# Splitting the inputs of a float32 channel mixing into float32r parts, one core of a Trainium2

## The chip, the core and the metric

The kernel runs on one NeuronCore of a Trainium2 chip. Its engines are TensorE (PE in the rows, with its weight loads shown apart as PEld), VectorE (DVE), ScalarE (ACT), GpSimd (POOL) and SyncE (SP, which only issues transfers here). Each runs its own list of instructions in order, and they meet at semaphores. The metric is device time in microseconds. Times below are microseconds from the start of the profiled span unless another unit is named.

## What is computed

```python
W = cond_weights[condition]                    # one 32 x 32 matrix for each of 128 batches
h = einsum('bct,bcd->bdt', x, W)               # x: (128, 32, 512); mixes the 32 channels
z = einsum('bsd,od->bso', h, W_ffn) + b        # 512 -> 512
u = einsum('bsd,edr->ebsr', h, A)              # 512 -> 8 experts x 16
m = einsum('ebsr,ero,e->bso', u, B, p_scores)  # back to 512
gamma = minimum(0.5 * norm(z) / (norm(m) + 1e-6), 1.0)
out = x + z + gamma * m
```

## The kernel before

The 128 batches of 32 channels are 4096 rows of 512 numbers. They are cut into 32 tiles of 128 rows (four batches), and the kernel takes two tiles, j = 0 and 1, in each of its 16 steps. Steps 0 and 1, a hardware loop over steps 2 to 13 in pairs, and steps 14 and 15 all run the same function `step`, written once for each engine. What is written first in that function runs first on that engine.

For each tile GpSimd gathers the rows of the mixing matrices that its four batches chose (`gather`, into `mix_row`, 128x32) and spreads them into a 128x128 block-diagonal matrix `mix` (`spread`, L226). `mix_channels` (L453) then makes the transposed mixed tile h: four chunks, in each of which a 128x128 piece of `x_sb` is the stationary operand and `mix` the moving one, in float32. These are 128 matmuls in the program, which leave 256 records in the trace, two for each.

The other products are already done in float32r parts. ScalarE copies h out of PSUM with a cast to float32r (`ht_hi`, L280), VectorE subtracts that from the exact value (`ht_lo`, L353), and each product is the sum of three passes hi·hi, hi·lo and lo·hi: z with 512 moving columns (L474 to L478, 12 passes a tile), u with 256 columns for both tiles together (L488 to L490, 12 passes a step), m with 512 columns (L501 to L503, 3 passes a tile). Each of these leaves one record for one matmul.

TensorE's order in step s is z(0), u, mixing of tile 0 of step s+1, z(1), m(0), mixing of tile 1 of step s+1, m(1). So the mixing works one step ahead. VectorE's order is: add the bias to z(0) (L401), `ut_lo` (L427), `ht_lo` of tile 0 of the next step, bias for z(1), the three small operations of gamma for tile 0 (L407, L410, L415) and its output (L421), `ht_lo` of tile 1 of the next step, gamma and output of tile 1. GpSimd adds the residual (L258), issues the gathers for two steps ahead behind the residual of tile 0, and spreads the matrices for the next step. `x_sb` has two buffers for each tile, `mix`, `mix_row`, `h_ps`, `z_ps` and `m_ps` one for each tile.

Before the first step, TensorE runs 15 bf16 matmuls on zeros while the first data come, and then the mixing of step 0. The weight matrix is split into parts there too (`split_w`, in ScalarE and VectorE), and a and b after it.

Of the kernel before, what the change touches and what calls it, by code (L numbers as in the profile page):

```python
# [5 lines left out]
F32 = mybir.dt.float32  # L6
# [12 lines left out]
def adaln_ffn(nc, x, cond, cond_w, w_t, bias, a_t, b_lora, p_scores, out):  # L19
# [26 lines left out]
    with ExitStack() as ctx:  # L46
# [30 lines left out]
        index_now = slots(sb, "index_now", TILES, [P, 1], I32)  # L77
        own_block = sb("own_block", [P, nbatch, chan])
        mix_row = slots(sb, "mix_row", TILES, [P, chan])
        mix = slots(sb, "mix", TILES, [P, nbatch, chan])  # L80

        x_sb = [slots(sb, f"x_sb{par}_", TILES, [P, feat]) for par in range(2)]

        ht_hi = sb("ht_hi", [P, K, TILES * P], F32R)
        ht_lo = sb("ht_lo", [P, K, TILES * P], F32R)
# [41 lines left out]
        b_lo_done = sem("b_lo_done")  # L127
        index_done = slots(sem, "index_done", TILES)

        mix_done = slots(sem, "mix_done", TILES)  # L130
        h_done = slots(sem, "h_done", TILES)
        ht_hi_done = slots(sem, "ht_hi_done", TILES)
# [71 lines left out]
        @block.gpsimd  # L204
        def _(pool):
            nc.gpsimd.iota(part_col[:, :], pattern=[[0, 1]], base=0, channel_multiplier=1).then_inc(part_done, 1)


            def take_index(s, j):

                nc.gpsimd.tensor_copy(index_now[j][:, :], mix_index[:, bass.ds(s * TILES + j, 1)])\
                    .then_inc(index_done[j], 1)

            def gather(j, index=None):
                index = index_now[j][:, 0:1] if index is None else index
                nc.gpsimd.indirect_dma_start(  # L216
                    out=mix_row[j][:, :], out_offset=None, in_=mix_rows,
                    in_offset=bass.IndirectOffsetOnAxis(ap=index, axis=0),
                ).then_inc(mix_row_in[j], 16)

            def spread(s, j):

                pool.wait_ge(mix_row_in[j], 16 * s + 16)

                wait_freed(pool, h_done[j], s)
                nc.gpsimd.tensor_tensor(mix[j][:, :, :], own_block[:, :, :],  # L226
                                        mix_row[j][:, :].unsqueeze(1).to_broadcast([P, nbatch, chan]),
                                        ALU.mult).then_inc(mix_done[j], 1)

            pool.wait_ge(mix_index_done, 1)  # L230
            for j in range(TILES):
                gather(j, mix_index[:, j:j + 1])
            pool.wait_ge(block_set, nbatch)
            for j in range(TILES):
                spread(0, j)
                take_index(1, j)
            for j in range(TILES):
                pool.wait_ge(mix_done[j], 1)
                pool.wait_ge(index_done[j], 1)
                gather(j)  # L240

            def step(s, pair, par, has_next, has_after_next):
                for j in range(TILES):
                    if has_next:
                        spread(s + 1, j)
                    if has_after_next:
                        take_index(s + 2, j)
                if has_after_next:
                    for j in range(TILES):

                        pool.wait_ge(mix_done[j], s + 2)
                        pool.wait_ge(index_done[j], s + 2)
                for j in range(TILES):
                    pool.wait_ge(z_biased[j], s + 1)

                    wait_freed(pool, out_done[j], s)
                    pool.wait_ge(x_in[par][j], 16 * pair + 16)
                    nc.gpsimd.tensor_tensor(resid[j][:, :], z_sb[j][:, :], x_sb[par][j][:, :], ALU.add)\  # L258
                        .then_inc(resid_done[j], 1)
                    if has_after_next and j == 0:  # L260
                        for i in range(TILES):
                            gather(i)

            pairs(pool, step)

        @block.scalar
        def _(act):
# [5 lines left out]
            def split_w(k):  # L273
                act.wait_ge(w_in[k], 16)
                nc.scalar.copy(w_hi[:, k, :], w_raw[:, k, :]).then_inc(w_hi_done, 1)

            def split_ht(j, s):

                act.wait_ge(h_done[j], s + 1)
                nc.scalar.copy(ht_hi[:, :, j * P:(j + 1) * P], h_ps[j][:, :, :]).then_inc(ht_hi_done[j], 1)  # L280
# [5 lines left out]
            for k in range(K // 2, K):  # L286
# [2 lines left out]
            act.dma_start(a_raw[:, :, :], a_t.rearrange("(k p) r -> p k r", p=P)).then_inc(a_in, 16)  # L289
            act.dma_start(bias_all[:, :], bias.rearrange("(a o) -> a o", a=1).to_broadcast([P, O]))\  # L290
                .then_inc(bias_in, 16)
            for k in range(2, K - 1):
                split_w(k)
            split_ht(0, 0)
            split_w(K - 1)
            split_ht(1, 0)
            act.wait_ge(a_in, 16)
            nc.scalar.copy(a_hi[:, :, :], a_raw[:, :, :]).then_inc(a_hi_done, 1)
            act.wait_ge(b_scaled_done, 1)
            nc.scalar.copy(b_hi[:, :], b_scaled[:, :]).then_inc(b_hi_done, 1)  # L300

            def step(s, pair, par, has_next, has_after_next):
                def square_z(j):
                    act.wait_ge(z_biased[j], s + 1)

                    wait_freed(act, out_done[j], s)
                    nc.scalar.activation(z_squares[j][:, :], z_sb[j][:, :], ACT.Square,  # L307
                                         accum_out=sumsq[j][:, 0:1]).then_inc(z_squared[j], 1)

                def square_m(j):  # L310
                    act.wait_ge(m_done[j], s + 1)
                    nc.scalar.activation(m_squares[j][:, :], m_ps[j][:, :], ACT.Square,  # L312
                                         accum_out=sumsq[j][:, 1:2]).then_inc(m_squared[j], 1)

                def norm_z(j):
                    act.wait_ge(z_squared[j], s + 1)
                    nc.scalar.activation(z_norm[j][:, :], sumsq[j][:, 0:1], ACT.Sqrt, scale=CLAMP * CLAMP)\
                        .then_inc(z_norm_done[j], 1)

                def norm_m(j):  # L320
                    act.wait_ge(m_squared[j], s + 1)
                    nc.scalar.activation(m_norm[j][:, :], sumsq[j][:, 1:2], ACT.Sqrt)\  # L322
                        .then_inc(m_norm_done[j], 1)

                square_z(0)
                act.wait_ge(u_done, s + 1)
                nc.scalar.copy(ut_hi[:, :], u_ps[:, :]).then_inc(ut_hi_done, 1)  # L327
                norm_z(0)
                if has_next:
                    split_ht(0, s + 1)  # L330
                    square_z(1)
                    square_m(0)
                    norm_z(1)
                    norm_m(0)
                    split_ht(1, s + 1)
                    square_m(1)
                    norm_m(1)
                else:

                    for j in range(TILES):  # L340
                        square_m(j)
                        norm_m(j)
                    square_z(1)
                    norm_z(1)
# [2 lines left out]

        @block.vector
        def _(dve):
            def split_ht(j, s):  # L350
                dve.wait_ge(ht_hi_done[j], s + 1)
                at = slice(j * P, (j + 1) * P)
                nc.vector.tensor_tensor(ht_lo[:, :, at], h_ps[j][:, :, :], ht_hi[:, :, at].bitcast(F32),  # L353
                                        ALU.subtract).then_inc(ht_lo_done[j], 1)
# [20 lines left out]
                nc.vector.tensor_tensor(w_lo[:, k, :], w_raw[:, k, :], w_hi[:, k, :].bitcast(F32),  # L375
                                        ALU.subtract).then_inc(w_lo_done, 1)

            for k in range(K - 1):
                split_w(k)
            split_ht(0, 0)  # L380
            split_w(K - 1)
            split_ht(1, 0)
            dve.wait_ge(a_hi_done, 1)
            nc.vector.tensor_tensor(a_lo[:, :, :], a_raw[:, :, :], a_hi[:, :, :].bitcast(F32),
                                    ALU.subtract).then_inc(a_lo_done, 1)
# [4 lines left out]
            dve.wait_ge(b_hi_done, 1)  # L390
            nc.vector.tensor_tensor(b_lo[:, :], b_scaled[:, :], b_hi[:, :].bitcast(F32), ALU.subtract)\
                .then_inc(b_lo_done, 1)
            dve.wait_ge(bias_in, 16)

            def step(s, pair, par, has_next, has_after_next):
                def add_bias(j):
                    dve.wait_ge(z_done[j], s + 1)

# [13 lines left out]
                def output(j):  # L412
# [9 lines left out]
                                                   scalar=gam[j][:, 2:3], in1=resid[j][:, :],  # L422
                                                   op0=ALU.mult, op1=ALU.add).then_inc(out_done[j], 1)

                add_bias(0)
                dve.wait_ge(ut_hi_done, s + 1)
                nc.vector.tensor_tensor(ut_lo[:, :], u_ps[:, :], ut_hi[:, :].bitcast(F32), ALU.subtract)\  # L427
                    .then_inc(ut_lo_done, 1)
                if has_next:
                    split_ht(0, s + 1)  # L430
                    add_bias(1)
# [15 lines left out]
        def _(pe):  # L447
            def mix_channels(j, s, pair, par):

                pe.wait_ge(x_in[par][j], 16 * pair + 16)  # L450
                pe.wait_ge(mix_done[j], s + 1)
                for k in range(K):
                    last = nc.tensor.matmul(h_ps[j][:, k, :], x_sb[par][j][:, k * P:(k + 1) * P],  # L453
                                            mix[j][:, :, :], start=True, stop=True)
                last.then_inc(h_done[j], 1)


# [92 lines left out]
```

## Time and profile before

| | |
|---|---|
| device time, median of 3 runs | 188.45 us (187.32 to 189.8) |
| span of the profiled execution, first to last instruction | 185.5 us |
| VectorE busy | 93.9 us (51%) |
| ScalarE busy | 75.1 us (41%) |
| GpSimd busy | 91.0 us (49%) |
| 16 DMA engines | 104 GB/s mean; the largest queue 27.4% of their time |

The span lies 2.95 us under the median of the runs, which is the time around the first and the last instruction together with what varies from run to run. Busy matmul records overlap one another, since each is shown from its issue to the modelled end of its drain; the distance from one start to the next is the time that a matmul costs in a row of them. In a stream of matmuls the mixing's records are merged into one line of the timeline.

### The profile page before, as it was taken

Reading aid. Unit: us, or ns where it says so; the run is one execution under the profiler, and the core shown is the slowest. Engines: PE = TensorE matmul, PEld = TensorE weight load, DVE = VectorE, ACT = ScalarE, POOL = GpSimd, SP = SyncE. Lnnn points to the kernel's source line nnn. Section 1 sums busy time; section 2 is a strip of 40 time slices with the busy share of each in tenths; the row PEclk is TensorE's granted clock in tenths of the full one; section 3 lists DMA queues with packets and bytes.
Section 4 is the critical chain, followed back from the end, with each engine's and each line's share of the span. In section 5 each row is a group of like instructions: output and inputs, shape, how many; then the busy total and the mean of one; then the engine's idle time right before and its main releaser. Section 6 shows DMA issues by size and latency. Waiting matters only on the chain.

```text
span 185.5 us, 3292 instructions
## 1 busy us (share of the span) xinstructions
PE 171.0 (92%) x943; PEld 145.0 (78%) x943; DVE 93.9 (51%) x226; ACT 75.1 (41%) x247; POOL 91.0 (49%) x131
## 2 busy tenths in 40 slices
PE   7509999999999999999999999999999999999970
PEld 1108988888898989888888989898888889898840
DVE  1412637364563737383645637373736455373733
ACT  2303433353636343333536363433335363634331
POOL 0316472746547282727465473828274654622202
PEclk9965999999999999999999999999999999999995
DMA  1871014332332414333432224242333213240302
GB/s 59 300 235 53 4 64 117 117 117 97 85 117 65 168 64 159 75 113 117 115 108 70 113 79 155 64 160 73 113 117 116 111 66 117 63 167 0 115 1 113
DMA packets 11918, 19.28 MB, mean 104 GB/s; under 512 B 1800, under 2 KB 2952, under 8 KB 11912
## 3 DMA queue, kind: packets, MB, share of 16 engines
q1 hardware_dynamic: 9640, 17.11, 27.4%
q10 hardware_dynamic: 1248, 1.57, 2.6%
q0 software_dynamic: 1024, 0.53, 1.2%
q8 instruction: 3, 0.05, 0.1%
q14 instruction: 3, 0.02, 0.0%
HBM read 10.81 MB, written 8.39 MB: 104 GB/s over the span
## 4 chain that ended last, share of the span: by engine, by line
PE 83%; DMA 6%; issue 5%; DVE 1%; POOL 1%; POOLq 1%; ACT 1%; DVEq 0%
PE h_ps L453 16%; PE z_ps L474 15%; PE z_ps L478 15%; PE z_ps L476 15%; PE u_ps L490 4%; PE u_ps L488 4%; PE u_ps L489 4%; PE m_ps L501 4%; PE m_ps L502 3%; PE m_ps L503 3%; DMA mix_row<-in_cond_w,mix_index 3%; DMA cond_all<-in_cond 3%; POOLq L46 1%; POOL resid L258 1%; DVE out_sb L421 0%
## 5 line engine op out<-in xcount | busy, mean ns | idle before, releaser
L258 POOL TENSOR_TENSOR resid<-z_sb,x_sb 128x512 f32<-128x512 f32 x32 | 41.0, 1283 | 71.4 <-DVE z_sb L401 71.4
L307 ACT ACTIVATE z_squares<-z_sb 128x512 f32<-128x512 f32 x32 | 20.2, 630 | 89.3 <-DVE z_sb L401 89.3
L474 PE MATMUL z_ps<-w_hi,ht_hi 128*128 128x512 f32 x128 | 51.9, 405 | 0.0
L478 PE MATMUL z_ps<-w_hi,ht_lo 128*128 128x512 f32 x128 | 50.6, 395 | 0.0
L476 PE MATMUL z_ps<-w_lo,ht_hi 128*128 128x512 f32 x128 | 50.6, 395 | 0.0
L453 PE MATMUL h_ps<-mix,x_sb 128*128 128x128 f32 x256 | 35.2, 284 | 7.2 <-POOL mix L226 7.2
L453 PEld LDWEIGHTS h_ps<-mix,x_sb 128*128 128x128 f32 x256 | 33.9, 200 | 8.7 <-issue 7.5
L401 DVE TENSOR_TENSOR z_sb<-z_ps,bias_all 128x512 f32<-128x512 f32 x32 | 22.0, 688 | 21.9 <-PE z_ps L478 21.9
L216 POOL DMA_INDIRECT mix_row<-in_cond_w,index_now x30 | 29.6, 986 | 6.8 <-issue 5.7
L478 PEld LDWEIGHTS z_ps<-w_hi,ht_lo 128*128 128x128 f32 x128 | 24.1, 188 | 5.7
L476 PEld LDWEIGHTS z_ps<-w_lo,ht_hi 128*128 128x128 f32 x128 | 24.2, 189 | 4.9
L474 PEld LDWEIGHTS z_ps<-w_hi,ht_hi 128*128 128x128 f32 x128 | 24.1, 189 | 4.9
L353 DVE TENSOR_TENSOR ht_lo<-h_ps,ht_hi 128x512 fp32r<-128x512 f32 x32 | 22.0, 686 | 9.4 <-ACT ht_hi L280 9.4
L421 DVE SCALAR_TENSOR_TENSOR out_sb<-m_ps,gam,resid 128x512 f32<-128x512 f32 x32 | 24.0, 751 | 2.4 <-POOL resid L258 0.2
L280 ACT CAST ht_hi<-h_ps 128x512 fp32r<-128x512 f32 x32 | 18.4, 574 | 7.2 <-PE h_ps L453 7.2
L312 ACT ACTIVATE m_squares<-m_ps 128x512 f32<-128x512 f32 x32 | 18.9, 589 | 1.9 <-PE m_ps L503 1.9
L407 DVE TENSOR_SCALAR gam<-m_norm 128x1 f32<-128x1 f32 x32 | 4.8, 149 | 26.9 <-ACT m_norm L322 26.9
L490 PE MATMUL u_ps<-ht_hi,a_lo 128*128 128x256 f32 x64 | 18.1, 283 | 0.0
L489 PE MATMUL u_ps<-ht_lo,a_hi 128*128 128x256 f32 x64 | 18.1, 283 | 0.0
L488 PE MATMUL u_ps<-ht_hi,a_hi 128*128 128x256 f32 x64 | 18.1, 283 | 0.0
L226 POOL TENSOR_TENSOR mix<-own_block,mix_row 128x128 f32<-128x128 f32 x32 | 14.9, 467 | 5.8 <-DMA mix_row<-in_cond_w,mix_index 4.9
L427 DVE TENSOR_TENSOR ut_lo<-u_ps,ut_hi 128x256 fp32r<-128x256 f32 x16 | 6.8, 424 | 16.8 <-ACT ut_hi L327 16.8
(38 smaller groups left out, 163.4 us busy)
## 6 DMA issues: line engine op xcount, KB each, us to landing
x_sb<-in_x SPq DMA_DIRECT2D x32, 256.0 KB, 2.7
out<-out_sb SPq DMA_DIRECT2D x32, 256.0 KB, 2.0
w_raw<-in_w_t ACTq DMA_DIRECT2D x4, 256.0 KB, 4.3
mix_row<-in_cond_w,index_now POOLq DMA_INDIRECT x30, 2.5
a_raw<-in_a_t ACTq DMA_DIRECT2D x1, 256.0 KB, 5.0
bias_all<-in_bias ACTq DMA_DIRECT2D x1, 256.0 KB, 6.6
b_raw<-in_b_lora SPq DMA_DIRECT2D x1, 256.0 KB, 6.2
cond_all<-in_cond SPq DMA_DIRECT2D x1, 64.0 KB, 5.1
```

What stands on the lines that cost most here:

```text
L216: nc.gpsimd.indirect_dma_start(out=mix_row[j][:, :], out_offset=None, in_=mix_rows, in_offset=bass.IndirectOffsetOnAxis(ap=index, axis=0), ...
L258: nc.gpsimd.tensor_tensor(resid[j][:, :], z_sb[j][:, :], x_sb[par][j][:, :], ALU.add)\
L353: nc.vector.tensor_tensor(ht_lo[:, :, at], h_ps[j][:, :, :], ht_hi[:, :, at].bitcast(F32), ALU.subtract).then_inc(ht_lo_done[j], 1)
L401: nc.vector.tensor_tensor(z_sb[j][:, :], z_ps[j][:, :], bias_all[:, :], ALU.add)\
L421: nc.vector.scalar_tensor_tensor(out=out_sb[j][:, :], in0=m_ps[j][:, :], scalar=gam[j][:, 2:3], in1=resid[j][:, :], op0=ALU.mult, op1=ALU. ...
L453: last = nc.tensor.matmul(h_ps[j][:, k, :], x_sb[par][j][:, k * P:(k + 1) * P], mix[j][:, :, :], start=True, stop=True)
L474: nc.tensor.matmul(z_ps[j][:, :], ht_hi[:, k, rows_j], w_hi[:, k, :], start=(k == 0), stop=False)
L476: nc.tensor.matmul(z_ps[j][:, :], ht_hi[:, k, rows_j], w_lo[:, k, :], start=False, stop=False)
L478: last = nc.tensor.matmul(z_ps[j][:, :], ht_lo[:, k, rows_j], w_hi[:, k, :], start=False, stop=(k == K - 1))
L488: nc.tensor.matmul(u_ps[:, :], a_hi[:, k, :], ht_hi[:, k, :], start=(k == 0), stop=False)
L489: nc.tensor.matmul(u_ps[:, :], a_hi[:, k, :], ht_lo[:, k, :], start=False, stop=False)
L490: last = nc.tensor.matmul(u_ps[:, :], a_lo[:, k, :], ht_hi[:, k, :], start=False, stop=(k == K - 1))
```

## The change

x is split as the other operands are: ScalarE casts the tile (`x_hi`), VectorE subtracts (`x_lo`). The gathered rows of the mixing matrices are split likewise into `mix_parts`, and GpSimd spreads both parts, so two 128x128 operations stand for one. The mixing of a chunk is three float32r matmuls of 128 columns. In each step from step 1 on, the splits for step s+1 stand at the head of ScalarE's and VectorE's lists, except that of x's tile 1, which stands behind `ut_hi` and `ut_lo`. The splits for steps 0 and 1 stand before the first step. `mix_channels` now waits for `x_lo` and for both spreads, and `spread` waits for VectorE's part of the matrix where it waited for the gather.

```diff
 # GpSimd
             def spread(s, j):
-                pool.wait_ge(mix_row_in[j], 16 * s + 16)
+                pool.wait_ge(mix_lo_done[j], s + 1)
                 wait_freed(pool, h_done[j], s)
-                nc.gpsimd.tensor_tensor(mix[j][:, :, :], own_block[:, :, :],
-                                        mix_row[j][:, :].unsqueeze(1).to_broadcast([P, nbatch, chan]),
-                                        ALU.mult).then_inc(mix_done[j], 1)
+                for part in range(2):
+                    nc.gpsimd.tensor_tensor(mix[j][:, part, :, :], own_block[:, :, :],
+                                            mix_parts[j][:, part, :].bitcast(F32).unsqueeze(1)
+                                            .to_broadcast([P, nbatch, chan]),
+                                            ALU.mult).then_inc(mix_done[j], 1)
 # ScalarE
+            def split_x(j, s, pair, par):
+                act.wait_ge(x_in[par][j], 16 * pair + 16)
+                wait_freed(act, h_done[j], s)
+                nc.scalar.copy(x_hi[j][:, :], x_sb[par][j][:, :]).then_inc(x_hi_done[j], 1)
+            def split_mix(j, s):
+                act.wait_ge(mix_row_in[j], 16 * s + 16)
+                wait_freed(act, mix_done[j], 2 * s)
+                nc.scalar.copy(mix_parts[j][:, 0, :], mix_row[j][:, :]).then_inc(mix_hi_done[j], 1)
...
-            for k in range(2, K - 1):
+            for k in range(2, K):
                 split_w(k)
-            split_ht(0, 0)
-            split_w(K - 1)
-            split_ht(1, 0)
+            for j in range(TILES):
+                split_x(j, 0, 0, 0)
+            for j in range(TILES):
+                split_mix(j, 0)
+            for j in range(TILES):
+                split_ht(j, 0)
...
+                if has_next and not first:
+                    split_x(0, s + 1, pair + par, 1 - par)
+                    for j in range(TILES):
+                        split_mix(j, s + 1)
                 square_z(0)
                 act.wait_ge(u_done, s + 1)
                 nc.scalar.copy(ut_hi[:, :], u_ps[:, :]).then_inc(ut_hi_done, 1)
+                if has_next and not first:
+                    split_x(1, s + 1, pair + par, 1 - par)
 # VectorE
+            def split_x(j, s, par):
+                dve.wait_ge(x_hi_done[j], s + 1)
+                nc.vector.tensor_tensor(x_lo[j][:, :], x_sb[par][j][:, :], x_hi[j][:, :].bitcast(F32),
+                                        ALU.subtract).then_inc(x_lo_done[j], 1)
+            def split_mix(j, s):
+                dve.wait_ge(mix_hi_done[j], s + 1)
+                nc.vector.tensor_tensor(mix_parts[j][:, 1, :], mix_row[j][:, :],
+                                        mix_parts[j][:, 0, :].bitcast(F32), ALU.subtract)\
+                    .then_inc(mix_lo_done[j], 1)
...
+            for j in range(TILES):
+                split_x(j, 1, 1)
+                split_mix(j, 1)
             dve.wait_ge(bias_in, 16)
...
+                if has_next and not first:
+                    split_x(0, s + 1, 1 - par)
+                    for j in range(TILES):
+                        split_mix(j, s + 1)
                 add_bias(0)
                 dve.wait_ge(ut_hi_done, s + 1)
                 nc.vector.tensor_tensor(ut_lo[:, :], u_ps[:, :], ut_hi[:, :].bitcast(F32), ALU.subtract)\
                     .then_inc(ut_lo_done, 1)
+                if has_next and not first:
+                    split_x(1, s + 1, 1 - par)
 # TensorE
             def mix_channels(j, s, pair, par):
-                pe.wait_ge(x_in[par][j], 16 * pair + 16)
-                pe.wait_ge(mix_done[j], s + 1)
+                pe.wait_ge(x_lo_done[j], s + 1)
+                pe.wait_ge(mix_done[j], 2 * s + 2)
                 for k in range(K):
-                    last = nc.tensor.matmul(h_ps[j][:, k, :], x_sb[par][j][:, k * P:(k + 1) * P],
-                                            mix[j][:, :, :], start=True, stop=True)
+                    at = slice(k * P, (k + 1) * P)
+                    nc.tensor.matmul(h_ps[j][:, k, :], x_hi[j][:, at], mix[j][:, 0, :, :], start=True, stop=False)
+                    nc.tensor.matmul(h_ps[j][:, k, :], x_hi[j][:, at], mix[j][:, 1, :, :], start=False, stop=False)
+                    last = nc.tensor.matmul(h_ps[j][:, k, :], x_lo[j][:, at], mix[j][:, 0, :, :],
+                                            start=False, stop=True)
                 last.then_inc(h_done[j], 1)
```

The prologue of VectorE changes as ScalarE's does, and ScalarE's splits for step 1 stand behind `b_hi` as VectorE's stand behind `b_lo`.

On VectorE, where one step passes into the next inside the loop, the program of before has these rows; L415 and L421 finish tile 1 of step s-1 (`gam` is gamma, `out_sb` the output tile), and L401 adds the bias to z(0) of step s:

```order
L415 TENSOR_SCALAR gam<-gam,z_norm 128x1
L421 SCALAR_TENSOR_TENSOR out_sb<-m_ps,gam,resid 128x512
L401 TENSOR_TENSOR z_sb<-z_ps,bias_all 128x512
L427 TENSOR_TENSOR ut_lo<-u_ps,ut_hi 128x256
```

The changed program has at the same place:

```order
L469 TENSOR_SCALAR gam<-gam,z_norm 128x1
L475 SCALAR_TENSOR_TENSOR out_sb<-m_ps,gam,resid 128x512
L386 REGISTER_ALU
L387 TENSOR_TENSOR x_lo<-x_sb_0,x_hi 128x512
L392 TENSOR_TENSOR mix_parts<-mix_row,mix_parts 128x32 x2
L455 TENSOR_TENSOR z_sb<-z_ps,bias_all 128x512
L485 TENSOR_TENSOR ut_lo<-u_ps,ut_hi 128x256
L387 TENSOR_TENSOR x_lo<-x_sb_1,x_hi 128x512
```

Three subtractions for step s+1 now stand between the output of tile 1 of step s-1 and the bias of z(0), and a fourth behind `ut_lo`.

On GpSimd, the rows of before between the residual of tile 1 of one step and that of tile 0 of the next, for steps 1 and 2:

```order
L258 TENSOR_TENSOR resid<-z_sb,x_sb_1 128x512
L226 TENSOR_TENSOR mix<-own_block,mix_row 128x128
L211 COPY index_now<-mix_index 128x1
L226 TENSOR_TENSOR mix<-own_block,mix_row 128x128
L211 COPY index_now<-mix_index 128x1
L258 TENSOR_TENSOR resid<-z_sb,x_sb_0 128x512
```

and of the changed program:

```order
L267 TENSOR_TENSOR resid<-z_sb,x_sb_1 128x512
L234 TENSOR_TENSOR mix<-own_block,mix_parts 128x128 x2
L218 COPY index_now<-mix_index 128x1
L234 TENSOR_TENSOR mix<-own_block,mix_parts 128x128 x2
L218 COPY index_now<-mix_index 128x1
L267 TENSOR_TENSOR resid<-z_sb,x_sb_0 128x512
```

Each tile's matrix takes two operations, and both read `mix_parts`, which VectorE finishes, where the one of before read `mix_row`, which the gather filled.

## Rows read from the trace of the kernel before

**Rows 1.** The page: busy time of each engine, share of the span, instructions
```profile
PE 171.0 (92%) x943; PEld 145.0 (78%) x943; DVE 93.9 (51%) x226; ACT 75.1 (41%) x247; POOL 91.0 (49%) x131
```
**Rows 2.** Who TensorE waited for: total us, times, longest
```profile
PE h_ps L453 <- POOL mix L226: 7.2, 1, 7.2
```
**Rows 3.** Timeline of TensorE, one step: start, duration, line; [idle before]
```profile
66.60 0.41 PE L501 MATMUL m_ps<-b_hi,ut_hi 128*128 128x512 f32 x1
...
67.30 1.05 PE L453 MATMUL h_ps<-mix,x_sb 128*128 128x128 f32 x8
68.11 0.48 PE L501 MATMUL m_ps<-b_hi,ut_hi 128*128 128x512 f32 x1
68.43 0.39 PE L502 MATMUL m_ps<-b_lo,ut_hi 128*128 128x512 f32 x1
...
68.89 0.39 PE L474 MATMUL z_ps<-w_hi,ht_hi 128*128 128x512 f32 x1
...
71.69 0.28 PE L488 MATMUL u_ps<-ht_hi,a_hi 128*128 128x256 f32 x1
...
73.12 1.05 PE L453 MATMUL h_ps<-mix,x_sb 128*128 128x128 f32 x8
73.93 0.48 PE L474 MATMUL z_ps<-w_hi,ht_hi 128*128 128x512 f32 x1
74.24 0.39 PE L476 MATMUL z_ps<-w_lo,ht_hi 128*128 128x512 f32 x1
```
**Rows 4.** Timeline of TensorE's weight loads, the same step
```profile
73.90 0.19 PEld L474 LDWEIGHTS z_ps<-w_hi,ht_hi 128*128 128x128 f32 x1
74.01 0.19 PEld L476 LDWEIGHTS z_ps<-w_lo,ht_hi 128*128 128x128 f32 x1
```
**Rows 5.** Timeline of VectorE across the same step
```profile
66.80 0.69 DVE L401 TENSOR_TENSOR z_sb<-z_ps,bias_all 128x512 f32<-128x512 f32 x1 [1.39 <-PE z_ps L478]
69.09 0.15 DVE L407 TENSOR_SCALAR gam<-m_norm 128x1 f32<-128x1 f32 x1 [1.60 <-ACT m_norm L322]
...
71.86 0.75 DVE L421 SCALAR_TENSOR_TENSOR out_sb<-m_ps,gam,resid 128x512 f32<-128x512 f32 x1
72.53 0.68 DVE L401 TENSOR_TENSOR z_sb<-z_ps,bias_all 128x512 f32<-128x512 f32 x1
74.25 0.42 DVE L427 TENSOR_TENSOR ut_lo<-u_ps,ut_hi 128x256 fp32r<-128x256 f32 x1 [1.05 <-ACT ut_hi L327]
```
**Rows 6.** Timeline of ScalarE there: norm of m(1), and its next work
```profile
70.15 0.20 ACT L322 ACTIVATE m_norm<-sumsq 128x1 f32<-128x1 f32 x1
73.24 0.63 ACT L307 ACTIVATE z_squares<-z_sb 128x512 f32<-128x512 f32 x1 [2.88 <-DVE z_sb L401]
```
**Rows 7.** Timeline of GpSimd there
```profile
68.82 0.46 POOL L226 TENSOR_TENSOR mix<-own_block,mix_row 128x128 f32<-128x128 f32 x1
69.22 0.18 POOL L211 COPY index_now<-mix_index 128x1 int32 x1
```
**Rows 8.** Timeline of the start: first spreads, first mixing, z(0), `b_lo`, m(0)
```profile
13.74 0.45 POOL L226 TENSOR_TENSOR mix<-own_block,mix_row 128x128 f32<-128x128 f32 x1 [3.82 <-DMA mix_row<-in_cond_w,mix_index]
...
14.34 3.62 PE L453 MATMUL h_ps<-mix,x_sb 128*128 128x128 f32 x16 [7.18 <-POOL mix L226]
15.42 0.46 POOL L226 TENSOR_TENSOR mix<-own_block,mix_row 128x128 f32<-128x128 f32 x1 [1.09 <-DMA mix_row<-in_cond_w,mix_index]
...
17.84 0.47 PE L474 MATMUL z_ps<-w_hi,ht_hi 128*128 128x512 f32 x1
...
20.99 0.69 DVE L391 TENSOR_TENSOR b_lo<-b_scaled,b_hi 128x512 fp32r<-128x512 f32 x1 [0.69 <-ACT b_hi L300]
...
25.83 0.39 PE L501 MATMUL m_ps<-b_hi,ut_hi 128*128 128x512 f32 x1
```
**Rows 9.** Busy time of TensorE and its granted clock (PEclk) in two stretches
```profile
14.30:17.30 3.00, 2.96 (x14) 0.50 0.10 39
68.90:79.10 10.20, 10.20 (x60) 1.00 0.34 106
```

More of the change, by code:

```diff
@@ L79, in adaln_ffn @@
         mix_row = slots(sb, "mix_row", TILES, [P, chan])
-        mix = slots(sb, "mix", TILES, [P, nbatch, chan])
+        mix_parts = slots(sb, "mix_parts", TILES, [P, 2, chan], F32R)
+        mix = slots(sb, "mix", TILES, [P, 2, nbatch, chan], F32R)
         x_sb = [slots(sb, f"x_sb{par}_", TILES, [P, feat]) for par in range(2)]
+        x_hi = slots(sb, "x_hi", TILES, [P, feat], F32R)
+        x_lo = slots(sb, "x_lo", TILES, [P, feat], F32R)
         ht_hi = sb("ht_hi", [P, K, TILES * P], F32R)
@@ L128, in adaln_ffn @@
         index_done = slots(sem, "index_done", TILES)
+        mix_hi_done = slots(sem, "mix_hi_done", TILES)
+        mix_lo_done = slots(sem, "mix_lo_done", TILES)
+        x_hi_done = slots(sem, "x_hi_done", TILES)
+        x_lo_done = slots(sem, "x_lo_done", TILES)
         mix_done = slots(sem, "mix_done", TILES)
@@ L237, in _ @@
             for j in range(TILES):
-                pool.wait_ge(mix_done[j], 1)
+                pool.wait_ge(mix_lo_done[j], 1)
                 pool.wait_ge(index_done[j], 1)
@@ L249, in step @@
                     for j in range(TILES):
-                        pool.wait_ge(mix_done[j], s + 2)
+                        pool.wait_ge(mix_lo_done[j], s + 2)
                         pool.wait_ge(index_done[j], s + 2)
@@ L300, in _ @@
             nc.scalar.copy(b_hi[:, :], b_scaled[:, :]).then_inc(b_hi_done, 1)
+            for j in range(TILES):
+                split_x(j, 1, 0, 1)
+                split_mix(j, 1)
             def step(s, pair, par, has_next, has_after_next):
+                first = isinstance(s, int) and s == 0
                 def square_z(j):
@@ L376, in split_w @@
                                         ALU.subtract).then_inc(w_lo_done, 1)
-            for k in range(K - 1):
+            for k in range(K):
                 split_w(k)
-            split_ht(0, 0)
-            split_w(K - 1)
-            split_ht(1, 0)
+            for j in range(TILES):
+                split_x(j, 0, 0)
+            for j in range(TILES):
+                split_mix(j, 0)
+            for j in range(TILES):
+                split_ht(j, 0)
             dve.wait_ge(a_hi_done, 1)
@@ L392, in _ @@
                 .then_inc(b_lo_done, 1)
+            for j in range(TILES):
+                split_x(j, 1, 1)
+                split_mix(j, 1)
             dve.wait_ge(bias_in, 16)
             def step(s, pair, par, has_next, has_after_next):
+                first = isinstance(s, int) and s == 0
                 def add_bias(j):
@@ L423, in output @@
                                                    op0=ALU.mult, op1=ALU.add).then_inc(out_done[j], 1)
+                if has_next and not first:
+                    split_x(0, s + 1, 1 - par)
+                    for j in range(TILES):
+                        split_mix(j, s + 1)
                 add_bias(0)
```

## Prediction

> **What bounds the kernel now.** I read the page's busy times first. TensorE is busy 171.0 of 185.5 us, no other engine for much more than half [rows 1]. Matmul records overlap, so that alone proves little, and the list of waits decides: TensorE waited for another engine once during the products, 7.2 us before its first mixing [rows 2]. Its timeline then gives the step as a sum of starts. With H for the start of m(0), here 66.60: m(0) takes 0.70 (to 67.30), z 2.80 (68.89 to 71.69), u 1.43 (to 73.12), and m(1) 0.70 again [rows 3]. The mixing's line merges eight records. The z behind it starts its second matmul at 74.24, its first therefore at 74.24 - 0.232 = 74.01 (0.232 is a 512-column pass: 2.80 / 12), so the mixing takes 74.01 - 73.12 = 0.89 a tile, 0.111 a record. One step is 2 x (0.70 + 0.89 + 2.80) + 1.43 = 10.21, and 14 steps lie between m(0) of step 0 at 25.83 [rows 8] and that of step 14; the stretch of one step has no gap and the full clock [rows 9]. TensorE is the bound from the first product on.
>
> The next question is how much room the others have. VectorE adds the bias to z(1) at H + 0.20, idles for ScalarE's norm until H + 2.49, and is then busy in one piece through both outputs up to the bias of z(0) at 72.53, which is H + 5.93; z(0) had been complete from 71.69 [rows 5]. The next mixing starts at H + 6.52. That stretch of VectorE is tied to H, not to when z(0) ends. ScalarE is through with the norm of m(1) at 70.35 and idle until 73.24 [rows 6]. GpSimd spreads the next matrices at 68.82, H + 2.2, over 4 us before TensorE needs the first [rows 7].
>
> **TensorE's own work.** A chunk changes from one float32 matmul (two records, 2 x 0.111 = 0.222) to three float32r matmuls of 128 columns. The trace has none that narrow. Below, a row of them could cost its columns only: from 256 to 512 columns the spacing grows from 1.43 / 12 = 0.119 to 0.232, or 0.057 for 128 columns, which leaves 0.119 - 0.057 = 0.062. Above, it could cost what a float32 matmul of that width does, 0.222. Between them lies the weight load, which every pass makes. Where z follows a short wait, its two loads start 0.11 apart, 73.90 and 74.01 [rows 4], and the first z matmul is recorded 0.08 longer than its neighbours and streams from 74.01, 0.11 behind its load [rows 3, 4]. So a load holds the array for about 0.11 before columns can run. Under 256 or 512 columns that is hidden; under 0.057 of columns it isn't. I take 0.111, the mixing's own spacing with the same loads. A tile then takes 12 x 0.111 = 1.33, 0.44 more than before: where loads set the pace, fewer columns save nothing, and a chunk has three loads where it had two.
>
> **The new chain.** VectorE's x_lo(0) and mix_lo of step s+1 are queued behind the output of tile 1 of step s-1 and ahead of the bias of z(0). They cannot start before H + 5.93, when that bias started before. A 128x512 subtraction costs about 0.62 from start to start (0.69 with overlap), and one of 128x32 about 0.20 (0.42 for 128x256 and 0.69 for 128x512 give 0.001 for a column [rows 5]). mix_lo(0) is done at H + 6.75. GpSimd takes it up about 0.09 later (VectorE's bias at 66.80 + 0.69, GpSimd's residual at 67.58, so the handoff is small [rows 5]; I use that 0.09), and the spread is now two operations, 0.40 + 0.46 = 0.86 [rows 7]. It ends at H + 7.70. From a spread's end to the load of the mixing is 0.12 and to its first column another 0.11 (14.19 to 14.34 for the record [rows 8]; the load as above). TensorE can stream the mixing of tile 0 from H + 7.93.
>
> TensorE would be ready at H + 0.70 + 1.33 + 0.70 + 2.80 + 1.43 = H + 6.96. It waits 0.97. Behind the waiting mixing stand z(1) and the next m(0), thus the next H, so the delay comes round in each step and is not recovered. The period is 7.93 + 1.33 + 2.80 = 12.06, against 10.21: +1.85. That sum holds 12 passes, not 24, since the tile-1 mixing lies under the chain.
>
> **What is hidden.** ScalarE's casts for s+1 start when norm(1) is done, about H + 3.9, and end before H + 5.3; VectorE asks from H + 5.93. If ScalarE were late by more than 0.6, each further us would be a us a step. x and the gathered rows of step s+1 were asked for in step s-1, and must now be in at H + 3.9 rather than H + 6.5; x has 2.6 us less room. The second x split stands behind ut_lo and feeds the mixing of tile 1, which needs it 4 us later. ut_lo itself moves about 1 us (it is at 74.25 [rows 5]), with m(0) over 2 us behind it. GpSimd gains 0.9 us of work in a step with 3.6 us idle. These cost nothing. Nor do the stores: they follow outputs whose places don't move against H.
>
> **The start.** The first matrix arrives at 13.74 and the second at 15.42 [rows 8]. Cast, subtraction (0.20 each) and handoffs (0.1 each) add 0.6, the second spread 0.4, so the mixing starts about 15.3. The clock granted there is 0.50, the 1.2 GHz level, and TensorE had been idle 7.2 us; it stayed so for some 3.2 us of work, at 3.62 / 16 = 0.226 a record [rows 8, 9]. Taken so again: 14 passes to 18.5, ten more at 0.111, and z(0) starts at 19.6, +1.8. b_lo ended 3.84 after that start (21.68 - 17.84) and now ends at 23.5. The splits for step 1 are behind it, and x_lo, mix_lo, the spreads and handoffs (0.62 + 0.20 + 0.09 + 0.86 + 0.23) allow the mixing at 25.5, so m(0) of step 0 comes at 25.5 + 1.33 + 2.80 = 29.6, where it was at 25.83: +3.8.
>
> **The sum**, against the profiled span: start +3.8; 14 periods x 1.85 = +25.9; the last mixing +0.44; end unchanged. 185.5 + 30.1 = 215.6, and with 2.95 between span and median 218.6 us.
>
> **A rule beside this.** "TensorE: Matmul & The Clock Gate", section "Back-to-back issue gap", in the Trainium skill puts a sustained pair of load and matmul of 128 columns at about 81 ns. By it a tile's mixing would be 0.97, the period 11.70, and the time, estimated, some 6 us under my sum. The loads of the trace, 0.11 apart, speak for the slower pace in float32r.
>
> **Rivals.** (1) The load is hidden: a pass costs 0.062, a tile 0.75. The chain still sets the period, 7.93 + 0.75 + 2.80 = 11.48, +1.27 x 14 = 17.8; start about +2.2, last mixing -0.14: 205.4 span, 208.3 us. For it, loads do run under matmuls; against it, 0.11 between two of them. (2) A narrow float32r pass runs at float32's rate, 0.222: a tile takes 2.66, TensorE is ready at H + 8.29, after the chain, and is the bound at 13.75 a step: +3.54 x 14 = 49.6, last +1.8, start +7.9: 247.8 us. For it, no row shows full rate below 256 columns; against it, the program issues one matmul for each pass, as for z. (3) The loads set the pace but the chain is short enough, by 1 us or more: 2 x 0.44 x 14 = 12.3 + 3.8 + 0.4 = 205.0 us. Against it, each link is a row of now. (4) Not slower: TensorE remains the bound and passes cost only their columns. It has 12 x 0.062 = 0.75 for 0.89, wins 0.14 x 30 = 4.2 and loses 2.2 at the start: 186.5 us. It decides only under 0.074 a pass, and if the mixing could start at H + 6.38, 1.55 before what the chain allows.
>
> **The numbers.** Forecast 0.62; (1) 0.13; (2) 0.11; (3) 0.10; (4) 0.04. The forecast's own range comes from 0.107 to 0.119 a pass and 0.2 us either way in the chain: 214 to 224. Of 204 to 224, what is left out is (2), (4) and the forecast's edges. Two per cent, 3.8 us, is about what can be told from no change here: slower 0.95, same 0.04, faster 0.01.
>
> **What would show it.** The mixing's 12 records of a tile in 1.33 us. A wait of TensorE for GpSimd's spread, about 1 us, 14 times, and one of 1.5 to 2 in step 0; steps of 12.06. On VectorE, x_lo(0) directly behind the output of tile 1. If these waits are absent and the steps take 11.1, (3) holds; if they stand beside records 0.06 apart, (1). Wrong altogether if the clock falls in the 1 us waits (each us at half clock costs 0.5), or if x lands after ScalarE asks.

## The result and the profile after

| | before | after |
|---|---|---|
| device time, median | 187.91 us | 217.49 us |
| ratio, 95% interval | | 1.158 (1.154 to 1.163) |
| profiled span | 185.5 us | 215.3 us |

The forecast was 218.6 us, 1.1 too long. The span grew by 29.8 us, where the sum had 30.1; the other 0.8 us is the distance from span to median, taken as 2.95 and here 2.2 (217.49 - 215.3). On the page, TensorE's share of the span falls while its busy time and the number of its instructions rise:

```profile
PE 192.6 (89%) x1071; PEld 162.7 (76%) x1071; DVE 118.5 (55%) x290; ACT 99.9 (46%) x311; POOL 110.2 (51%) x163
...
PEclk9955799999999999999999999999999999999996
```

The list of waits of TensorE and its weight loads, total us, times, longest:

```profile
PE h_ps L514 <- POOL mix L234: 15.3, 15, 6.2
PEld h_ps L514 <- POOL mix L234: 10.3, 12, 1.2
```

Before, there was one such wait, ahead of the first mixing [rows 2]; 6.2 us of the new total are that one, and the other fourteen, 9.1 us together, are new. The timeline of TensorE in the step that answers to [rows 3]:

```profile
78.18 0.40 PE L564 MATMUL m_ps<-b_hi,ut_hi 128*128 128x512 f32 x1
...
85.01 0.28 PE L553 MATMUL u_ps<-ht_hi,a_lo 128*128 128x256 f32 x1
85.89 0.33 PE L514 MATMUL h_ps<-mix,x_hi 128*128 128x128 f32 x1 [0.61 <-POOL mix L234]
86.06 0.28 PE L515 MATMUL h_ps<-mix,x_hi 128*128 128x128 f32 x1
86.17 0.27 PE L516 MATMUL h_ps<-mix,x_lo 128*128 128x128 f32 x1
...
87.29 0.45 PE L537 MATMUL z_ps<-w_hi,ht_hi 128*128 128x512 f32 x1
87.57 0.39 PE L539 MATMUL z_ps<-w_lo,ht_hi 128*128 128x512 f32 x1
...
90.14 0.39 PE L564 MATMUL m_ps<-b_hi,ut_hi 128*128 128x512 f32 x1
```

H is again the start of m(0), here 78.18. From one m(0) to the next is 90.14 - 78.18 = 11.96 us, against 10.21 before. Narrow passes stand 0.11 apart (86.06, 86.17). Counted from 85.95, one such distance ahead of the second pass, to the first column of z at 87.57 - 0.23 = 87.34, the mixing of a tile takes 1.39 us. u ends its columns at 85.13, so TensorE stood still for 0.82 us. Over the whole loop, m(0) of step 0 stands at 29.94 and that of step 14 at 198.01, so a mean step is 12.0 us.

VectorE and GpSimd at the same place:

```profile
83.44 0.75 DVE L475 SCALAR_TENSOR_TENSOR out_sb<-m_ps,gam,resid 128x512 f32<-128x512 f32 x1
84.11 0.68 DVE L387 TENSOR_TENSOR x_lo<-x_sb,x_hi 128x512 fp32r<-128x512 f32 x1
84.71 0.29 DVE L392 TENSOR_TENSOR mix_parts<-mix_row,mix_parts 128x32 fp32r<-128x32 f32 x2
84.91 0.68 DVE L455 TENSOR_TENSOR z_sb<-z_ps,bias_all 128x512 f32<-128x512 f32 x1
```

```profile
84.97 0.87 POOL L234 TENSOR_TENSOR mix<-own_block,mix_parts 128x128 fp32r<-128x128 f32 x2 [4.23 <-DVE mix_parts L392]
...
87.23 1.78 POOL L267 TENSOR_TENSOR resid<-z_sb,x_sb 128x512 f32<-128x512 f32 x1 [0.31 <-issue]
```

This is the chain of the prediction: output of tile 1, x_lo at H + 5.93, mix_lo, two spreads, mixing. GpSimd had been idle 4.23 us before it.

### The profile page after: what moved, and what is told of

The parts are those of the page before. It is cut to its first block and busy times, and to the rows that moved or that the text cites. A ratio compares the mean times of both kernels' runs of the same rounds, so it can differ in the third digit from the quotient of the medians.

```text
span 215.3 us, 3786 instructions
## 1 busy us (share of the span) xinstructions
PE 192.6 (89%) x1071; PEld 162.7 (76%) x1071; DVE 118.5 (55%) x290; ACT 99.9 (46%) x311; POOL 110.2 (51%) x163
## 5 line engine op out<-in xcount | busy, mean ns | idle before, releaser
L234 POOL TENSOR_TENSOR mix<-own_block,mix_parts 128x128 fp32r<-128x128 f32 x64 | 28.1, 458 | 69.7 <-DVE mix_parts L392 69.7
L267 POOL TENSOR_TENSOR resid<-z_sb,x_sb 128x512 f32<-128x512 f32 x32 | 46.5, 1453 | 18.1 <-DVE z_sb L455 13.0
L539 PE MATMUL z_ps<-w_lo,ht_hi 128*128 128x512 f32 x128 | 51.4, 402 | 0.0
L541 PE MATMUL z_ps<-w_hi,ht_lo 128*128 128x512 f32 x128 | 51.2, 400 | 0.0
L514 PE MATMUL h_ps<-mix,x_hi 128*128 128x128 f32 x128 | 36.2, 282 | 15.5 <-POOL mix L234 15.3
L514 PEld LDWEIGHTS h_ps<-mix,x_hi 128*128 128x128 f32 x128 | 25.5, 199 | 19.7 <-POOL mix L234 10.3
L516 PE MATMUL h_ps<-mix,x_lo 128*128 128x128 f32 x128 | 36.3, 284 | 0.0
L515 PE MATMUL h_ps<-mix,x_hi 128*128 128x128 f32 x128 | 36.3, 283 | 0.0
L515 PEld LDWEIGHTS h_ps<-mix,x_hi 128*128 128x128 f32 x128 | 25.6, 200 | 0.7
L516 PEld LDWEIGHTS h_ps<-mix,x_lo 128*128 128x128 f32 x128 | 25.7, 201 | 0.0
L387 DVE TENSOR_TENSOR x_lo<-x_sb,x_hi 128x512 fp32r<-128x512 f32 x32 | 22.5, 706 | 1.3
L301 ACT CAST ht_hi<-h_ps 128x512 fp32r<-128x512 f32 x32 | 18.5, 579 | 8.4 <-PE h_ps L516 8.4
L290 ACT CAST x_hi<-x_sb 128x512 fp32r<-128x512 f32 x32 | 19.7, 620 | 1.0 <-issue 1.0
```

Source lines behind the costliest of these rows:

```text
L234: nc.gpsimd.tensor_tensor(mix[j][:, part, :, :], own_block[:, :, :], mix_parts[j][:, part, :].bitcast(F32).unsqueeze(1) .to_broadcast([P, ...
L387: nc.vector.tensor_tensor(x_lo[j][:, :], x_sb[par][j][:, :], x_hi[j][:, :].bitcast(F32), ALU.subtract).then_inc(x_lo_done[j], 1)
L514: nc.tensor.matmul(h_ps[j][:, k, :], x_hi[j][:, at], mix[j][:, 0, :, :], start=True, stop=False)
L515: nc.tensor.matmul(h_ps[j][:, k, :], x_hi[j][:, at], mix[j][:, 1, :, :], start=False, stop=False)
L516: last = nc.tensor.matmul(h_ps[j][:, k, :], x_lo[j][:, at], mix[j][:, 0, :, :], start=False, stop=True)
L539: nc.tensor.matmul(z_ps[j][:, :], ht_hi[:, k, rows_j], w_lo[:, k, :], start=False, stop=False)
```

## The experiments

**The chain alone (e4).** TensorE mixes in float32 as before; the splits, both spreads and TensorE's waits stay. Not shown: the first spread reads the unsplit rows, so that this mixing has its operand, and the gathers wait for the spreads.

```diff
-                    nc.tensor.matmul(h_ps[j][:, k, :], x_hi[j][:, at], mix[j][:, 0, :, :], start=True, stop=False)
-                    nc.tensor.matmul(h_ps[j][:, k, :], x_hi[j][:, at], mix[j][:, 1, :, :], start=False, stop=False)
-                    last = nc.tensor.matmul(h_ps[j][:, k, :], x_lo[j][:, at], mix[j][:, 0, :, :],
-                                            start=False, stop=True)
+                    last = nc.tensor.matmul(h_ps[j][:, k, :], x_sb[par][j][:, at], mix[j][:, 0, :, :],
+                                            start=True, stop=True)
```

> All splits, both spreads and all waits stay, but TensorE mixes with the one float32 matmul a chunk of before (x and the unsplit matrix); x_hi, x_lo and the low matrix are made and not used. This is the cost of the chain alone. Theory: mixing starts 7.76 us behind m(0) as now, then 0.89 + 2.80: a step of 11.45 us, 0.49 x 14 + 0.4 less than now: 210 us. If passes alone cost, it would be back at 188 to 190 us.

Measured 209.1 us, 1.110 (1.105 to 1.115) of before. With TensorE's own work back at what it was, 70 per cent of the loss are still there. The steps are 11.57 us long by the starts of the mixing:

```profile
81.89 1.16 PE L514 MATMUL h_ps<-mix,x_sb 128*128 128x128 f32 x8 [1.01 <-POOL mix L235]
...
93.46 1.16 PE L514 MATMUL h_ps<-mix,x_sb 128*128 128x128 f32 x8 [1.12 <-POOL mix L235]
```

Less work on TensorE only lengthens its wait, from 0.6 to 1.1 us as recorded.

**The passes alone (e2).** The splits for tile 0 and both matrices go ahead of gamma and output of tile 1, one step earlier, on VectorE as on ScalarE:

```diff
-                if has_next and not first:
-                    split_x(0, s + 1, 1 - par)
-                    for j in range(TILES):
-                        split_mix(j, s + 1)
                 add_bias(0)
...
                     split_ht(1, s + 1)
+                    if has_after_next:
+                        split_x(0, s + 2, par)
+                        for j in range(TILES):
+                            split_mix(j, s + 2)
                     recip_m(1)
                     output(1)
```

> The splits for x's tile 0 and both mixing matrices move from the head of a step to before gamma and output of tile 1 of the step before, on ScalarE and VectorE. Theory: the chain ends before TensorE is ready, the wait is gone, a step is bound by TensorE alone at 11.15 us, 0.8 x 14 = 11 us off 217.5: 206 us, and what is left against before (18 us) is the price of 12 passes of 0.111 for 8 records of 0.111 a tile plus the start. Rival (x or the gathered rows come too late for the earlier place): VectorE and its outputs are held up and the time is 210 us or more.

Measured 205.21 us, 1.089 (1.085 to 1.094). The waits of the loop are gone, and three are left, nearly all of it the first:

```profile
PE h_ps L514 <- POOL mix L234: 7.8, 3, 6.5
```

```profile
81.39 0.22 PE L514 MATMUL h_ps<-mix,x_hi 128*128 128x128 f32 x1
...
92.50 0.22 PE L514 MATMUL h_ps<-mix,x_hi 128*128 128x128 f32 x1
```

A step is 11.11 us, the sum of TensorE's work.

**Neither (e9).** The place of e2 with the float32 mixing of e4.

> e2 and e4 together: the splits and both spreads are all made, at the early place, but TensorE mixes with the float32 matmul of before; the parts are not used. Theory (the loss has two parts, the passes and the late chain, and the work of the splits itself is hidden): both are gone, a step takes 10.2 to 10.3 us, and what is left is the later start (2 to 3 us): 190 to 192 us. Rival (the added work on VectorE, GpSimd and their shared path slows the steps by itself): 195 us or more.

Measured 190.46 us, 1.015 (1.010 to 1.020). Steps take 90.13 - 79.91 = 10.22 us by m(0):

```profile
79.91 0.40 PE L562 MATMUL m_ps<-b_hi,ut_hi 128*128 128x512 f32 x1
...
90.13 0.40 PE L562 MATMUL m_ps<-b_hi,ut_hi 128*128 128x512 f32 x1
```

So at the early place the added work on VectorE, ScalarE and GpSimd costs nothing in the steps. By profiled spans, the loss of 29.8 us divides into 12.4 for the place of the splits (215.3 to 202.9), 14.2 for the passes (202.9 to 188.7) and 3.2 for the rest (188.7 to 185.5), of which 2.7 is the later m(0) of step 0. The two large shares depend on the order in which they are taken away. By e4 the passes go first and bring 8.9 (215.3 to 206.4), and the place then brings 17.7 (206.4 to 188.7): while TensorE waits for the chain, the passes of tile 1 lie under that wait and cost nothing, and only once the chain is out of the way does every pass count.

**What sets the pace of a pass (e3).**

Each pass becomes two of half the columns, each with a load of its own.

```diff
-                    nc.tensor.matmul(h_ps[j][:, k, :], x_hi[j][:, at], mix[j][:, 0, :, :], start=True, stop=False)
...
+                    for half in range(2):
+                        n = slice(half * nbatch // 2, (half + 1) * nbatch // 2)
+                        h_half = h_ps[j][:, k, half * P // 2:(half + 1) * P // 2]
+                        nc.tensor.matmul(h_half, x_hi[j][:, at], mix[j][:, 0, n, :], start=True, stop=False)
+                        nc.tensor.matmul(h_half, x_hi[j][:, at], mix[j][:, 1, n, :], start=False, stop=False)
+                        last = nc.tensor.matmul(h_half, x_lo[j][:, at], mix[j][:, 0, n, :],
+                                                start=False, stop=True)
```

> Each pass of 128 moving columns becomes two of 64, with the same stationary operand loaded for both; same result, same columns, twice the loads. Theory (the weight load sets the pace): a pass of 64 columns still takes 0.111 us, a tile's mixing 24 x 0.111 = 2.66 us, TensorE is ready after the chain and a step takes 13.75 us: about 247 us. Rival (float32r columns are slow in narrow passes, two cycles a column): 0.055 us a pass, a tile stays at 1.33 us, 217 to 218 us.

Measured 258.49 us, 1.372 (1.367 to 1.378): slower, as the weight load has it, but 11 us more than expected. The timeline of TensorE, with m(0) of three steps in a row, and of its loads:

```profile
93.89 0.39 PE L567 MATMUL m_ps<-b_hi,ut_hi 128*128 128x512 f32 x1
...
102.76 0.28 PE L518 MATMUL h_ps<-mix,x_hi 128*128 128x64 f32 x1
102.87 0.28 PE L519 MATMUL h_ps<-mix,x_lo 128*128 128x64 f32 x1
...
105.54 0.40 PE L544 MATMUL z_ps<-w_hi,ht_lo 128*128 128x512 f32 x1
105.77 0.60 PE L540 MATMUL z_ps<-w_hi,ht_hi 128*128 128x512 f32 x1
106.16 0.63 PE L542 MATMUL z_ps<-w_lo,ht_hi 128*128 128x512 f32 x1
106.59 0.63 PE L544 MATMUL z_ps<-w_hi,ht_lo 128*128 128x512 f32 x1
...
109.42 0.40 PE L567 MATMUL m_ps<-b_hi,ut_hi 128*128 128x512 f32 x1
...
123.47 0.40 PE L567 MATMUL m_ps<-b_hi,ut_hi 128*128 128x512 f32 x1
```

```profile
102.73 0.19 PEld L518 LDWEIGHTS h_ps<-mix,x_hi 128*128 128x128 f32 x1
102.84 0.19 PEld L519 LDWEIGHTS h_ps<-mix,x_lo 128*128 128x128 f32 x1
```

Half the columns, and the passes are still 0.11 apart, as are their loads. That excludes slow columns. The excess has three parts:

- Two of the fourteen steps lost the clock. In the one above, of 109.42 - 93.89 = 15.53 us, z's passes go from 0.23 to 0.43 apart, the 1.2 GHz level, for some 3 us, behind 24 narrow passes without a gap; the mean granted clock from 100 to 115 us was 0.89. The other step is that from 165.50 to 181.11. Together they cost 3.1 us.
- The other twelve have a granted clock of 1.00 and still take 14.02 us on average (the next one 123.47 - 109.42 = 14.05), 0.27 over the 13.75 of the expectation, 3.7 us in fourteen steps. The chain still ends last, by 0.12 us: u ends its columns at 102.19, the mixing of tile 0 streams from 102.31, and it takes 2.77 us, not 2.66.
- m(0) of step 0 stands at 37.77, where the sum had 25.83 + 7.9 = 33.7: 4.0 us. The granted clock was 0.50 from the first mixing to 27.2 and again from 34.2 to 37.4.

So the clock is a part of the excess and not all of it. Why it fell in two steps and held in twelve of the same work stays open. The changed kernel has 1.00 in all its steps.

**The type of the operands (e6).** e2 with bfloat16 for x_hi and x_lo, which are loaded, and for the matrices' parts, which move. It is less exact.

```diff
-        mix_parts = slots(sb, "mix_parts", TILES, [P, 2, chan], F32R)
-        mix = slots(sb, "mix", TILES, [P, 2, nbatch, chan], F32R)
+        mix_parts = slots(sb, "mix_parts", TILES, [P, 2, chan], BF16)
+        mix = slots(sb, "mix", TILES, [P, 2, nbatch, chan], BF16)
...
-        x_hi = slots(sb, "x_hi", TILES, [P, feat], F32R)
-        x_lo = slots(sb, "x_lo", TILES, [P, feat], F32R)
+        x_hi = slots(sb, "x_hi", TILES, [P, feat], BF16)
+        x_lo = slots(sb, "x_lo", TILES, [P, feat], BF16)
...
```

> The kernel of e2 with all parts of x and of the mixing matrices in bfloat16 in place of float32r: three passes of 128 columns in bf16, less exact. Theory (the load of four-byte weights sets 0.111 us a pass; the bf16 load of the warm-up was recorded at 0.10 against 0.19 us): a pass falls to 0.06 to 0.08 us, a tile's mixing to 0.75 to 0.97, and the time from 205 to 188 to 196 us. Rival (the issue of a matmul or any load sets 0.111 whatever the type): 205 us.

Measured 185.85 us, 0.991 (0.988 to 0.993) of before: a little faster, and better than the range expected. Passes, loads:

```profile
84.56 0.22 PE L516 MATMUL h_ps<-mix,x_hi 128*128 128x128 bf16 x1
84.61 0.22 PE L517 MATMUL h_ps<-mix,x_lo 128*128 128x128 bf16 x1
84.67 0.22 PE L515 MATMUL h_ps<-mix,x_hi 128*128 128x128 bf16 x1
84.73 0.22 PE L516 MATMUL h_ps<-mix,x_hi 128*128 128x128 bf16 x1
```

```profile
84.56 0.10 PEld L517 LDWEIGHTS h_ps<-mix,x_lo 128*128 128x128 bf16 x1
84.62 0.10 PEld L515 LDWEIGHTS h_ps<-mix,x_hi 128*128 128x128 bf16 x1
```

A pass is 0.056 us (84.56 to 84.73 for three), half of float32r's, with the same columns, the same number of loads and no wait in the loop in either. Counted to the first column of z as above (84.50 to 85.46 - 0.23), a tile takes 0.73 us, under the 0.89 of the float32 matmul. Both operands changed their type here. That the load is what got faster rests on two more readings: its own record falls from 0.19 to 0.10 us, and e3 shows that the moving columns do not set the pace.

**The order at the head of a step (e1).** The matrices' splits go ahead of x's, on VectorE as shown and on ScalarE alike.

```diff
                 if has_next and not first:
-                    split_x(0, s + 1, 1 - par)
                     for j in range(TILES):
                         split_mix(j, s + 1)
+                    split_x(0, s + 1, 1 - par)
```

> Only the order of three splits at the head of a step changes: the two of the mixing matrix ahead of x's, on ScalarE and VectorE. Theory (the mixing of tile 0 waits for a chain through VectorE's output of tile 1, its splits and GpSimd's two spreads): the spread starts 0.60 us earlier, TensorE's wait per step falls from 0.8 to about 0.2 us, and 14 steps take 8.4 us off 217.5: 209 us. Rival (TensorE waits for something else, x or a gather): no change, 217 us. Rival (narrow passes alone explain the loss and the wait costs nothing): 217 us.

Measured 215.25 us, 1.144 (1.137 to 1.151): a quarter of what the chain promised, and close to the rivals' figure. VectorE and GpSimd:

```profile
82.88 0.28 DVE L392 TENSOR_TENSOR mix_parts<-mix_row,mix_parts 128x32 fp32r<-128x32 f32 x2
83.08 0.69 DVE L387 TENSOR_TENSOR x_lo<-x_sb,x_hi 128x512 fp32r<-128x512 f32 x1
```

```profile
83.14 1.36 POOL L234 TENSOR_TENSOR mix<-own_block,mix_parts 128x128 fp32r<-128x128 f32 x2 [3.43 <-DVE mix_parts L392]
```

The matrices are ready 0.6 us earlier, but the two spreads take 1.36 instead of 0.87 us. The first one now runs beside x_lo, whose operands both lie in SBUF. **e5** shortens that subtraction to 64 of 512 columns, on top of e1; the rest of the low part of x in tile 0 is not made, and is wrong.

```diff
-                    split_x(0, s + 1, 1 - par)
+                    split_x(0, s + 1, 1 - par, 64)
```

> The kernel of e1 (mixing matrices split ahead of x), but from step 2 on VectorE's subtraction for x's tile 0 covers 64 of 512 columns; the rest of x_lo stays what an earlier step left there, so the low part of x is wrong in that tile. Theory (in e1 GpSimd's first spread took 0.95 instead of 0.45 us because it ran beside this subtraction, which reads two SBUF tensors): the spread is back at 0.45, TensorE's wait falls from 0.6 to about 0.2 us, and the time falls from 215.3 to about 209. Rival (the spread is slow for another reason, for instance its own inputs just written): the spread stays at 0.95 and the time within 1 us of 215.

Measured 209.32 us, 1.116 (1.110 to 1.123). The spreads from 60 to 185 us, min, median and max in ns:

```profile
L234 POOL TENSOR_TENSOR mix<-own_block,mix_parts x44: 446/452/485, 59.8 to 175.2; 128x128 fp32r<-128x128 f32 x44
```

and in e1, from 60 to 190 us:

```profile
L234 POOL TENSOR_TENSOR mix<-own_block,mix_parts x45: 445/450/947, 59.5 to 189.6; 128x128 fp32r<-128x128 f32 x45
```

The 0.5 us were the collision, and e5 is at the 209 us that e1 was expected to reach (span 207.7, e1 212.6). The chain was right, but a link's length depends on what runs beside it. The Trainium skill states this, in "GPSIMD Engine Reference", "Specifications": GpSimd's SBUF interfaces are shared with VectorE and contend with its instructions that have two SBUF inputs. The runs agree: up to 0.947 us for a spread beside the subtraction, 0.452 in the median without it, while the bias of z, whose one operand lies in PSUM, runs beside the spreads of the changed kernel and leaves them at 0.87 us for two.

**The start (e7, e8, e10).** Each has 32 warm-up matmuls in place of 15 (`WARM_UP = 32`), in the kernel before, the changed one, and e6.

> The kernel before with 32 warm-up matmuls in place of 15, so that TensorE is busy until the first mixing. Theory: the granted clock is full at the first mixing, its two tiles take 0.9 us each instead of 1.8, the second starts when its matrix is there (16.0) and z starts about 17.0 instead of 17.8: about 0.9 us less, 187.6 against 188.5. Rival: the start hangs on the gathers alone, no change.

> The changed kernel with 32 warm-up matmuls. Theory: the first narrow passes and z run at full clock, z(0) starts about 18.1 instead of 19.4 and takes 2.8 instead of 5.0 us, but the first step then waits for the splits behind b_lo; 1 to 2 us less, 216 us, and no stretch at half clock. Rival (narrow passes behind their loads do not hold the clock): it falls to half again within or behind the first mixings, as it did in the steps of e3, and the time stays at 217.5.

> e6 with 32 warm-up matmuls. Theory: full clock at the first narrow passes, 1 us less at the start as in e7, 184.9 against 185.85, and under the kernel before by 1.5 per cent. Rival (as in e8, the 1.5 us wait for the first matrix and the narrow passes let the clock fall again): no gain, 185.9.

e7: 186.6 us, 0.995 (0.992 to 0.998), a small gain as expected. e8: 216.98 us, 1.156 (1.151 to 1.161), not told apart from 1.158. e10: 185.25 us, 0.987 (0.982 to 0.992), the lowest of all, though its interval overlaps that of e6. The windows of TensorE in e8 (stretch, busy, granted clock, DMA share, GB/s), and the granted clock of e10 in 40 slices:

```profile
10.00:14.00 4.00, 3.70 (x10) 1.00 0.81 254
14.00:17.00 3.00, 1.75 (x9) 0.70 0.04 17
17.00:20.00 3.00, 3.00 (x16) 0.50 0.06 11
```

```profile
PEclk9999999999999999999999999999999999999997
```

In e8 the clock fell to half at the first float32r mixings, behind a wait of 1.5 us, and stayed there; in e10 it held through a wait of 1.7 us and the bf16 mixings. What part the wait has in e8 stays open; in e3 it fell behind narrow passes with no wait among them. These are single executions: e8's others have a mean granted clock of up to 0.987 over the span, where this one has 0.969, and two of e10's six have 0.980 and 0.988 where this one has 0.994. So how long the clock is down at the start varies from one execution to the next.

## Why the prediction was right, and where it was not

**The pass at 0.111 us: right, and by the reason given.** Passes stand 0.11 apart, a tile takes 1.39 us where 1.33 was forecast. e3 shows that halving the columns changes nothing, e6 that the type of the operands does, with the load's record falling beside the pass. The Trainium skill, "TensorE: Matmul & The Clock Gate", "LDWEIGHTS (loading the stationary operand)", gives P / 1.2 ns for P columns, 107 ns here: the trace agrees for float32r. The same page of the Trainium skill, in "Weight-path perf modes — Fast Weight Load (FWL) and DoubleRow", has a load about twice as fast, by measurement, for 128 columns of a type other than FP32: 0.056 us in bf16 agrees, and float32r behaves here as FP32 does. The 81 ns a pair that the prediction weighed from the Trainium skill is met by neither type: 111 and 56 ns.

**The chain: right, link by link.** x_lo started at 84.11 - 78.18 = H + 5.93, as forecast. The spreads ended at H + 7.66 (7.70), the mixing streamed from H + 7.77 (7.93), TensorE stood for 0.82 us (0.97), and the mean step is 12.0 us (12.06). The term was about 0.15 too long, most of it in the handoff from the spreads to the first column (0.11 where 0.23 was taken), and the tile's 1.39 for 1.33 gave back 0.06 of that. e2 has the step that the passes alone give (11.11, by the sum 10.21 + 0.88), e4 nearly that of the chain alone (11.55 on average, by the sum 7.93 + 0.89 + 2.80 = 11.62), and e9 shows that nothing else costs in the steps.

**"GpSimd gains 0.9 us of work ... these cost nothing": true of the time, not of the reason.** The residual of tile 0 takes 1.78 us where it runs beside x_lo of tile 1 (mean of all 1.45, against 1.28 before, by the page's groups). The prediction had no term for VectorE and GpSimd meeting in SBUF. It did no harm in the changed kernel, since nobody waits for that residual, but the expectation of e1, made by the same sum, was off by 6 us.

**The start: near in its sum, wrong in its working.** m(0) of step 0 came 4.1 us later (29.94), forecast 3.8. Of its steps, "the mixing starts about 15.3" failed: the first matrix came earlier and the mixing stood at 13.75. "14 passes to 18.5, ten more at 0.111" failed: the clock did not rise with the passes. And the wait of 1.5 to 2 us in step 0 did not come. TensorE's first narrow passes, its windows, and GpSimd's spreads for step 1:

```profile
14.42 0.41 PE L514 MATMUL h_ps<-mix,x_hi 128*128 128x128 f32 x1
14.63 0.41 PE L515 MATMUL h_ps<-mix,x_hi 128*128 128x128 f32 x1
```

```profile
13.70:19.30 5.60, 5.40 (x25) 0.50 0.12 42
19.30:24.10 4.80, 4.80 (x13) 0.50 0.02 3
24.10:30.00 5.90, 5.90 (x39) 0.99 0.13 46
```

```profile
23.98 1.26 POOL L234 TENSOR_TENSOR mix<-own_block,mix_parts 128x128 fp32r<-128x128 f32 x2 [4.89 <-DVE mix_parts L392]
```

Through 5.6 us of narrow passes, 0.21 apart, and 4.8 us of z the clock stayed at 0.50, where before it was up after about 3.2 us of mixing [rows 8, 9]. z of step 0 took 5.0 us for 2.8, and u ended only at 25.8. The spreads for step 1 were ready at 25.24, where the prediction's terms give 25.27. So not the splits behind `b_lo`, as the prediction had it, but TensorE at half clock set m(0) of step 0. That the one ends within half a microsecond of the other is luck, and the 3.8 rests on it.

**Rival (1), load hidden,** fell with e3. **Rival (2)** fell with the spacing. **Rival (3)** is what e2 builds by hand, 205.2 us for the 205.0 worked out. **Rival (4)** would need passes under 0.074 us: bf16 has them, and with the chain out of the way (e6) the time comes out 0.9 per cent under before, clear of noise though small.

## What to carry to other kernels

Count loads of the stationary operand, not columns: splitting a narrow matmul into more passes pays only if a pass costs its columns. With float32r and 128 columns it costs its load, 0.11 us, and the float32 matmul that three such passes replace costs 0.22. Before putting new work at the head of an engine's list, ask when that engine gets there, counted from the last point that the bound engine itself sets: idle time on average (VectorE at half load) didn't help here, and the same work 1.4 us earlier (x_lo at 90.09 - 85.53 = H + 4.56 in e2, at H + 5.93 in the changed kernel) was worth 12 us. Where VectorE subtracts two SBUF tensors, keep a GpSimd operation on the critical path out of its way.

## What was not expected of the hardware

- TensorE can lose its clock without a gap: in two of e3's fourteen steps, 24 passes of 64 float32r columns in 2.7 us, then z's passes 0.43 us apart for some 3 us. In the other twelve, and with 1.39 us of 128-column passes twice a step in the changed kernel, it held (1.00).
- At half clock a float32r pass of 128 columns costs 0.21 us (14.42 to 14.63), twice 0.11: a pass that is bound by its load follows the clock too.
- A bf16 pass of 128 columns with its load costs 0.056 us in a stream, under what e6 was expected to show.
- GpSimd's 128x128 multiplication took up to 0.947 us beside VectorE's subtraction of two SBUF tensors, and 0.45 alone. The collision goes both ways: in e1, x_lo of tile 1 took 1.80 us in a step in which GpSimd's residual, 1.29 us long, had started 0.04 us before it, and 0.69 alone.
